# A graph-network layer on one core: two bias vectors added by full 128-row fp32r TensorE passes in place of one-row fp32 passes

**Trace summary.** The page is one execution under the profiler, slowest core; times in us unless marked ns, Lnnn a source line. Parts: engine busy times, 40 slices in busy tenths (PEclk is TensorE's granted clock), DMA queues, the critical chain, the costliest instruction groups (busy, mean ns, idle before and its releaser), DMA issues.

```text
span 2081.0 us, 58915 instructions
## 1 busy us (share of the span) xinstructions
PE 2016.5 (97%) x15562; PEld 1878.8 (90%) x15562; DVE 1767.0 (85%) x4088; ACT 1536.2 (74%) x3784; POOL 1490.7 (72%) x1586
## 2 busy tenths in 40 slices
PE   5699999999999999999999999999999999999998
PEld 4599998899999999999999999999999999999997
DVE  8579998878888889788888897888888978888885
ACT  5577776677777777777777776777777767777774
POOL 7777777777777775677777756777777567777770
PEclk9899999999999999999999999999999999999998
DMA  9967777777777776677777766777777657777771
GB/s 275 300 212 223 234 218 212 215 212 226 230 230 230 227 229 190 199 229 227 227 226 227 227 201 204 230 227 227 226 227 227 203 184 229 229 230 223 230 233 60
DMA packets 274921, 458.64 MB, mean 220 GB/s; under 512 B 74768, under 2 KB 196750, under 8 KB 274814
## 3 DMA queue, kind: packets, MB, share of 16 engines
q1 hardware_dynamic: 199802, 256.19, 39.7%
q0 software_dynamic: 74144, 201.03, 33.7%
q10 hardware_dynamic: 868, 0.17, 0.1%
HBM read 399.04 MB, written 50.83 MB: 216 GB/s over the span
## 4 chain that ended last, share of the span: by engine, by line
PE 86%; DVE 5%; DMA 3%; issue 3%; POOL 1%; ACT 1%; SPq 1%; DVEq 0%; ACTq 0%; POOLq 0%
PE bank L1208 10%; PE bank L1175 9%; PE bank L1176 8%; PE bank L1179 8%; PE bank L1209 8%; PE bank L1178 8%; PE bank L1177 8%; PE bank L1152 7%; PE bank L1108 3%; PE bank L1107 2%; PE bank L1123 2%; PE bank L1140 2%; PE bank L1135 2%; PE bank L1136 2%; PE bank L1141 2%
## 5 line engine op out<-in xcount | busy, mean ns | idle before, releaser
L607 POOL DMA_INDIRECT area<-P_dram,idx x1498 | 1418.7, 947 | 517.9 <-issue 398.3
L753 ACT ACTIVATE hhi<-bank 128x512 fp32r<-128x512 f32 x784 | 471.8, 602 | 315.3 <-PE bank L1209 156.1
L983 DVE SCALAR_TENSOR_TENSOR hlo<-bank,hhi 128x512 fp32r<-128x512 f32 x784 | 537.5, 686 | 23.9 <-ACT hhi L753 18.7
L952 DVE TENSOR_TENSOR bank<-bank,area 128x512 f32<-128x512 f32 x749 | 518.2, 692 | 22.5 <-DMA area<-P_dram,idx 10.7
L1175 PE MATMUL bank<-whi,ehi 128*128 128x256 f32 x1568 | 511.2, 326 | 7.2 <-DVE hlo L983 7.1
L963 DVE TENSOR_TENSOR elo<-bank,ehi 128x256 fp32r<-128x256 f32 x784 | 328.5, 419 | 194.5 <-ACT ehi L747 180.8
L1208 PE MATMUL bank<-hhi,oh 128*128 128x258 f32 x1568 | 466.6, 319 | 0.0
L1179 PE MATMUL bank<-Qlo,ohT 128*128 128x256 f32 x1568 | 439.5, 280 | 0.0
L1176 PE MATMUL bank<-wlo,ehi 128*128 128x256 f32 x1568 | 439.1, 280 | 0.0
L1177 PE MATMUL bank<-whi,elo 128*128 128x256 f32 x1568 | 438.7, 280 | 0.0
L1178 PE MATMUL bank<-Qhi,ohT 128*128 128x256 f32 x1568 | 437.6, 279 | 0.0
(11 more groups left out here) (93 smaller groups left out, 2493.4 us busy)
## 6 DMA issues: line engine op xcount, KB each, us to landing
e_in<-in_edge_attr SPq DMA_DIRECT2D x112, 896.0 KB
row<-local_row_dram SPq DMA_DIRECT2D x112, 448.0 KB, 5.1
area<-P_dram,idx POOLq DMA_INDIRECT x1498
sums_dram<-zeros SPq DMA_DIRECT2D x116, 129.0 KB
win<-sums_dram SPq DMA_DIRECT2D x112, 129.0 KB
sums_dram<-win_out SPq DMA_DIRECT2D x112, 129.0 KB
P_dram<-area SPq DMA_DIRECT2D x25, 512.0 KB, 5.9
S_in<-sums_dram SPq DMA_DIRECT2D x98, 129.0 KB
```

The source lines that it names most:

```text
L607: nc.gpsimd.indirect_dma_start(out=P_in[:, b, t, :], out_offset=None, in_=P_dram[:, :], in_offset=bass.IndirectOffsetOnAxis(ap=idx[:, g.k ...
L753: nc.scalar.activation(hhi[:, v.k % 2, :, 0:HID], pre[v.k % 2], ACT.Relu).then_inc(s.hi_ok, 1)
L952: nc.vector.tensor_tensor(pre[b], pre[b], P_in[:, g.k % 2, 2 * at:2 * at + 2, :], ALU.add).then_inc(s.pre_ok, 1)
L983: nc.vector.scalar_tensor_tensor(hlo[:, b, :, 0:HID], pre[b], 0.0, hhi[:, b, :, 0:HID].bitcast(f32), ALU.max, ALU.subtract).then_inc(s.lo_ ...
```

**Old kernel.**

| what | value |
|---|---|
| time, median of 3 | 2085.24 us |
| profiled execution: its time / its span | 2082.8 us / 2081.0 us |
| granted TensorE clock, mean | 0.991 of full speed |
| busy, PE / PEld / DVE / ACT / POOL | 97% / 90% / 85% / 74% / 72% |
| share of the chain that ended last: PE / DVE / DMA / issue | 86% / 5% / 3% / 3% |
| L1108 (b1, 1 row x 256 columns), PE busy | 78.2 us in 224 instructions, two per use |
| L1141 (c2, 1 row x 128 columns), PE busy | 48.0 us in 196 instructions, two per use |
| POOL instructions in 400:800, 800:1200, 1200:1600, 1600:2000 us | 318, 306, 304, 304 |
| PE busy in the same four stretches | 399.75, 398.76, 398.94, 398.96 us of 400 |

**Computes.**

```python
h = relu(layernorm(x))                       # x: 12500 x 128 nodes
# edges: 200000, src and dst (dst sorted), edge_attr 200000 x 128
rel  = relu(concat(h[src], h[dst], edge_attr) @ re_w1 + b1) @ re_w2 + b2   # 384 -> 256 -> 128
agg  = segment_sum(rel, dst, 12500)
out  = x + relu(concat(h, agg) @ ea_w1 + c1) @ ea_w2 + c2                  # 256 -> 256 -> 128
```

**Patch.** Both bias vectors are loaded into partitions 0 and 32 of a scratch region. ScalarE rounds them to fp32r, and VectorE replaces partition 32 by what the rounding left. `biases` is zero elsewhere, and `pick` is a 128 x 128 fp32r matrix with ones in rows 0 and 32 and zeros elsewhere, so that pick-transposed times biases is high plus low part in each output row. Each use is one fp32r matmul over 128 rows where there was one fp32 matmul over one row. New semaphores order the setup, which is done once, in the first stage.

```diff
--- before.py
+++ after.py
@@ -89,13 +89,13 @@
         w1c = sb("w1c", [L, HID])
         whi = sb("whi", [L, HID], f32r)
         wlo = sb("wlo", [L, HID], f32r)
-        b1_row = sb("b1_row", [1, HID])
+        pick = sb("pick", [L, L], f32r)
+        biases = sb("biases", [L, HID + D], f32r)
         w2 = sb("w2", [L, 2, D])
         b2_all = sb("b2_all", [L, D])
         u1 = sb("u1", [L, 2, HID])
         c1 = sb("c1", [L, 2])
         u2 = sb("u2", [L, 2, D])
-        c2_row = sb("c2_row", [1, D])
         ident = sb("ident", [L, L])
         iota_free = sb("iota_free", [L, L])
         minus_part = sb("minus_part", [L, 1])
@@ -178,6 +178,7 @@
         ehi = sb("ehi", [L, 2, 2 * L], f32r)
         elo = sb("elo", [L, 2, 2 * L], f32r)
         dist = sb("dist", [L, 2, 2 * L])
+        bias_in = dist[:, :, :].rearrange("p b n -> p (b n)")[:, 0:HID + D]
         ohT = sb("ohT", [L, 2, 2, L], f32r)
         oh = sb("oh", [L, 2, 2, L], f32r)
         hhi = sb("hhi", [L, 2, 2, AW], f32r)
@@ -648,8 +649,9 @@
                 for j, g in enumerate(X_GROUPS):
                     act.dma_start(x_idx[:, j, :], src[g * GE:(g + 1) * GE].rearrange("(p t) -> p t", t=TG)).then_inc(x_idx_in[j], 16)
                 act.dma_start(w1a[:, :], re_w1[0:D, :]).then_inc(s.w1a_in, 16)
-                act.dma_start(b1_row[:, :], re_b1.rearrange("(o n) -> o n", o=1)).then_inc(s.b1_in, 16)
-                act.dma_start(c2_row[:, :], ea_b2.rearrange("(o n) -> o n", o=1)).then_inc(s.c2_in, 16)
+                for p in (0, 32):
+                    act.dma_start(bias_in[p:p + 1, 0:HID], re_b1.rearrange("(o n) -> o n", o=1)).then_inc(s.b1_in, 16)
+                    act.dma_start(bias_in[p:p + 1, HID:HID + D], ea_b2.rearrange("(o n) -> o n", o=1)).then_inc(s.c2_in, 16)
                 act.wait_ge(s.consts, 8)
 
 
@@ -686,6 +688,12 @@
                         q0 = (NG - 1) // 32 * 32
                         nc.scalar.activation(local[q0:NG, 0:OVER], local[q0:NG, 0:OVER], ACT.Identity, bias=fill_col[q0:NG, 0:1],
                                              scale=keep_col[q0:NG, 0:1]).then_inc(s.tail_masked, 1)
+                    if q == 8:
+                        act.wait_ge(s.b1_in, 32)
+                        act.wait_ge(s.c2_in, 32)
+                        act.wait_ge(s.picks, 4)
+                        for p in (0, 32):
+                            nc.scalar.copy(biases[p:p + 1, :], bias_in[p:p + 1, :]).then_inc(s.bias_hi, 1)
                     if q == 10:
                         act.wait_ge(s.weights_in, 112)
                         nc.scalar.copy(whi[:, :], w1c[:, :]).then_inc(s.whi_ok, 1)
@@ -793,6 +801,11 @@
             @block.vector
             def _(dve):
                 nc.vector.memset(x_in[:], 0.0).then_inc(s.x_fill, 1)
+                nc.vector.memset(biases[:].bitcast(f32), 0.0).then_inc(s.picks, 1)
+                nc.vector.memset(pick[:].bitcast(f32), 0.0).then_inc(s.picks, 1)
+                dve.wait_ge(s.picks, 2)
+                for p in (0, 32):
+                    nc.vector.memset(pick[p:p + 1, :].bitcast(f32), 1.0).then_inc(s.picks, 1)
                 nc.vector.memset(outside[:], 0.0).then_inc(s.first_ok, 1)
                 nc.vector.memset(hhi[:, :, :, HID:AW].bitcast(f32), 1.0).then_inc(s.fills, 1)
                 nc.vector.memset(hlo[:, :, :, HID:AW].bitcast(f32), 0.0).then_inc(s.fills, 1)
@@ -836,6 +849,8 @@
                     dve.wait_ge(s.weights_in, 112)
                     dve.wait_ge(s.whi_ok, 1)
                     nc.vector.tensor_tensor(wlo[:, :], w1c[:, :], whi[:, :].bitcast(f32), ALU.subtract).then_inc(s.wlo_ok, 1)
+                    dve.wait_ge(s.bias_hi, 2)
+                    nc.vector.tensor_tensor(biases[32:33, :], bias_in[32:33, :], biases[32:33, :].bitcast(f32), ALU.subtract).then_inc(s.bias_lo, 1)
 
                 def take_stats(q):
                     b = q % 2
@@ -1094,8 +1109,8 @@
                 make_P(NQ - 1)
 
                 pe.wait_ge(s.weights_in, 112)
-                pe.wait_ge(s.b1_in, 16)
-                pe.wait_ge(s.c2_in, 16)
+                pe.wait_ge(s.picks, 4)
+                pe.wait_ge(s.bias_lo, 1)
                 pe.wait_ge(s.wlo_ok, 1)
                 pe.wait_ge(s.fills, 2)
                 pe.wait_ge(s.hT_ok, NQ)
@@ -1105,7 +1120,7 @@
 
                     pe.wait_ge(hTw_sem[g.k % 2], 16 * g.uses(2))
                     nc.tensor.matmul(node_bank[1][:, 0:HID], hTw[:, g.k % 2, :], w1b[:, :], start=True, stop=False)
-                    nc.tensor.matmul(node_bank[1][:, 0:HID], ones[0:1, :], b1_row[:, :], start=False, stop=True).then_inc(s.Qw_ps, 1)
+                    nc.tensor.matmul(node_bank[1][:, 0:HID], pick[:, :], biases[:, 0:HID], start=False, stop=True).then_inc(s.Qw_ps, 1)
 
                 def node_slot(at, t):
                     if at == 0:
@@ -1138,7 +1153,7 @@
                         pe.wait_ge(s.U_ok, 2 * (t.i + 1))
                         for k in range(2):
                             nc.tensor.matmul(node_bank[0][:, 0:D], U[:, k, :], u2[:, k, :], start=(k == 0), stop=False)
-                        nc.tensor.matmul(node_bank[0][:, 0:D], ones[0:1, :], c2_row[:, :], start=False, stop=True).then_inc(s.o_ps, 1)
+                        nc.tensor.matmul(node_bank[0][:, 0:D], pick[:, :], biases[:, HID:HID + D], start=False, stop=True).then_inc(s.o_ps, 1)
 
                 def transpose_features(u):
                     g, at = u.group(PAIRS), u.k % PAIRS
@@ -1224,7 +1239,7 @@
                             for t in range(2):
                                 o = P_bank[0][half][:, t * HID:(t + 1) * HID]
                                 nc.tensor.matmul(o, g_hT[:, (2 * half + t) * L:(2 * half + t + 1) * L], w1b[:, :], start=True, stop=False)
-                                mm = nc.tensor.matmul(o, ones[0:1, :], b1_row[:, :], start=False, stop=True)
+                                mm = nc.tensor.matmul(o, pick[:, :], biases[:, 0:HID], start=False, stop=True)
                             mm.then_inc(s.g_Q_ps, 1)
 
                     run(pe, NQ, Q_step, 1, [(1, NQ)])
```

More of the change, by code:

```diff
@@ L221, in bass_gnn_preln_layer_kernel @@
         names = """c2_in w1a_in b1_in weights_in ident0 consts zeroed dst_in first_ok lead_ok local_ok spread_ok range_ok outside_ok
-            faults_ok flag_ps flag_ok tail_masked tail_cols row_ok local_st x_pad x_fill x_rest_in x_in0 x_in1 x_in2 x_in3 x_tile0 x_tile1 xs_ok xa_ok xd_ok xr_ok xn_ok hsT_ok iota_again whi_ok wlo_ok fills begins_in
+            faults_ok flag_ps flag_ok tail_masked tail_cols row_ok local_st x_pad x_fill x_rest_in x_in0 x_in1 x_in2 x_in3 x_tile0 x_tile1 xs_ok xa_ok xd_ok xr_ok xn_ok hsT_ok iota_again whi_ok wlo_ok picks bias_hi bias_lo fills begins_in
             stat_ok agg_ok std_ok rstd_ok h_ok hT_ps hT_ok P_ps P_ok P_st0 P_st1 P_st2 P_st3
```

**Outcome.** The edit saved 3.9% of the run time.

The changed kernel takes 2003.45 us (median of 4 runs, 2001.61 to 2005.69) against 2085.58 us in the same rounds; the ratio is 0.961, with a 95% interval of 0.959 to 0.963.

A forecast was written before the change was run, and what follows sets the result against it. The prediction took TensorE as the bound, busy 399 of every 400 us, with 105 us to save; GpSimd's gathers would stop the fall near 2005 us and VectorE take back a little, for 2017 us, range 1996 to 2043.

The forecast's parts named there:

- The price is the step from 128 rows to one row and back, on top of two fp32 passes in place of one fp32r pass: TensorE's bias additions: row switching plus the extra fp32 pass make a b1 addition hold it 0.62 us, a c2 addition 0.41.
- the 0.33 us gap: TensorE, weight load before L1108 at a b1 use: starts 0.33 us late with no wait named, 37.4 us over 112 uses.
- One fp32r pass costs about 0.12 us where there were two fp32 passes: TensorE's bias additions: one full fp32r pass should take about 0.12 us, and 0.09 more for following an fp32 matmul.
- TensorE alone would save 105 us: TensorE: about 0.6 us per b1 use, 68 us in 112; about 0.4 per c2 use, some 40 us in 98.
- 0.09 us for following an fp32 matmul: TensorE: extra time expected for the new fp32r bias pass because it follows an fp32 matmul, on top of about 0.12 us.
- the 0.4 us of a c2 use: TensorE at a c2 addition: it takes 0.41 us; the change was expected to save about 0.4 us, some 40 in 98 uses.
- the gathers' floor: GpSimd: last gather at about 1973 us plus about 30 us of work behind it, a floor near 2005 us.
- GpSimd comes next, with a floor near 2005 us: GpSimd: 1498 gathers every 1.25 us need 1877 us of a 1935 us stretch, leaving 58 us of slack.
- VectorE will take back a little more, for 2017 us: VectorE, 85% busy and waiting 154.7 us for ScalarE's copies, takes back a little in the short steps; forecast 2017 us.

**Why the forecast held, and where its terms were off.**

**The main cause.** A bias pass over one row held TensorE much longer than its work, and TensorE set the pace: from 400 us on it was busy in 399 of every 400 us. From the product ahead of the pass to the second matmul behind it, a b1 addition took 1.37 us before and 0.67 us after, a c2 addition 1.17 and 0.68. Over 112 and 98 uses that is 126 us of TensorE. The kernel gave back 82 (2085.58 to 2003.45 us), because GpSimd's 1498 gathers, which start at best every 1.25 us, then ran without a break.

**The price is the step from 128 rows to one row and back, on top of two fp32 passes in place of one fp32r pass: right.** With 128 rows and the fp32 format of before, a use fell by 0.38 us (b1 1.37 to 0.99, c2 1.17 to 0.79), 80 us in all, and the kernel took 2033.1 us. With one row and the new fp32r format it fell by 0.30 and 0.15 us, 48 us in all, the kernel took 2045.8 us, and the 0.33 us gap ahead of the one-row weight load stayed. On this the Trainium skill, "TensorEngine Tiling (Array Packing)", section "Key Properties", says that a change of tiling mode, not just of tile, drains TensorE. By that rule a drain would stand on both sides of such a pass. The trace with one row and fp32r fits: the weight load of the 128-row product starts 0.10 us ahead of its matmul, while the one-row load and the 128-row load behind it each start with their matmul and no earlier. Whether the one-row pass is run in a 32-row mode, no trace here shows.

**One fp32r pass costs about 0.12 us where there were two fp32 passes: right.** With both bias passes removed, the same stretches take 0.55 us (b1) and 0.57 us (c2). So a 128-row pass adds 0.12 us with 256 columns and 0.11 us with 128 columns in fp32r, and 0.44 and 0.22 us in fp32. The Trainium skill, "FP8 and Floating Point Precision", section "TensorE Precision Notes", has true fp32 as four passes through the array. With 256 columns the ratio measured here, 3.7, is near that; with 128 columns it is 2.0. The profile lists two instructions for each of these fp32 products.

**TensorE alone would save 105 us: mis-sized.** The prediction took 0.6 us for a b1 use and 0.4 for a c2 use, 68 and some 40 us; these add up to 108 less the setup, and it wrote 105. They measure 0.70 and 0.49, so 126 us. It had kept 0.09 us for following an fp32 matmul. That isn't paid: with no pass in between, the fp32 product and the first matmul of the sums take 0.55 us together, which is the product's 0.44 (its distance to a following fp32 pass, in the run with 128 rows in fp32) and a steady 0.11. With the product counted at 0.44, an estimate from these starts, the b1 saving is 0.09 ahead of the pass, 0.50 in it and 0.11 behind it, and the c2 saving 0.10, 0.29 and 0.10. By this estimate the 0.33 us gap of the weight loads was 0.09 us of lost matmul time, and the 0.4 us of a c2 use lacked the hand-overs. The miss didn't touch the forecast: 105 us less would also have ended below the gathers' floor.

**GpSimd comes next, with a floor near 2005 us: right, and this is what set the result.** The gathers now start every 1.25 us from 96.1 to 1969.4 us, with no wait above 0.5 us, and 32.7 us follow; the prediction had the last one at 1973 and about 30 us behind it. With both bias passes removed, 24 us less for TensorE, the kernel took 2003.3 us, the same as with them. With 13 gathers per group in place of 14 it took 1982.2. In the kernel before, the same gather less was worth 7.7 us. What the prediction lacked is that in the first 400 us there was no slack to use: 243 gathers stand between 95 and 400 us before the change and 244 after it, so the 19 b1 uses there, about 13 of the 126 us, bought nothing.

**VectorE will take back a little more, for 2017 us: the step that failed.** The prediction put 12 us on top of the gathers' floor. Nothing came on top: the gathers had no break, and TensorE had 126 us to give where the gathers could take 80. A loss of that kind exists where the limits are closer. With 128 rows and fp32, TensorE's saving alone would give 2005 us and the gathers 2003, and the kernel took 2033.1. The first 400 us account for about 7 of these 28 us (19 uses at 0.38). With the gathers shortened in both kernels the change was worth 94.7 us of the 126, and removing both passes, 24 us of TensorE, then gave only 11 (1982.2 to 1971.1). How much of this is VectorE's loop and how much the loads of edge features or the order of the steps stays open.

**What to carry to other kernels.**

Measure a small matmul by the distance between the full-size ones on its two sides, not by its own duration: a one-row pass among 128-row ones cost here up to 0.40 us in hand-overs, while a 128-row fp32r pass, nearly all zeros, costs 0.12. Before sizing a saving on the busiest engine, multiply out the issue cadence of the others, and do it by stretches: GpSimd looked 72% busy, yet 1498 gathers at 1.25 us left 62 us of slack, none of it in the first 400 us. That slack and the shorter end behind the last gather were the whole gain. Where one limit was clearly the last (2003 us, with TensorE's at 1959), it alone gave the time. Where two come close (2003 and 2005 us), expect some loss on top; it was 28 us here.

**What the runs showed of the hardware.**

- One row instead of 128 costs 0.38 to 0.40 us per b1 use and 0.34 to 0.38 per c2 use, for fp32 and fp32r alike, so the price is of the row count and not of the format.
- What a pass adds to the same stretch without one (256 columns, 128 columns): 0.12 and 0.11 us with 128 rows in fp32r, 0.44 and 0.22 with 128 rows in fp32, 0.52 and 0.45 with one row in fp32r, 0.82 and 0.60 with one row in fp32. In fp32r half the columns save next to nothing, in fp32 they save half.
- GpSimd is full at 74% busy: 1498 gathers follow each other every 1.25 us over 1873.3 us, of which 0.95 us each count as busy.
- PE's busy time understates what was freed: it fell by 101 us (2016.5 to 1915.6) where starts give 126. A matmul counts as busy for 0.28 us while the next may start 0.12 us after it, and short waits hide in that overlap: in the changed kernel the two L1167 transposes and L1190 start 0.40 us apart at 1001.49, where 0.14 is usual, and no idle time is shown between them.
